# Cross-attention probabilities transposed on VectorE in 32x32 blocks instead of on TensorE

## The diff under test

Quarters 0 to 62 are turned on VectorE right behind their normalization: 16 instructions, each of which takes 32 partitions with 4 batches x 32 columns of the probabilities, turns the four 32x32 blocks, and writes them to the mirrored place in `pt`, in another 32 partitions where the block is off the diagonal. TensorE's four transposes and ScalarE's copy of them are left to the last quarter (63). VectorE then signals `xp_sb` itself.

```diff
+SQ = 32
+LAST = 8 * GROUPS - 1
@@ ScalarE, quarter
-                if back:
-                    act.wait_ge(xt_mm, c)
+                if back and not front:
+                    act.wait_ge(xt_mm, 1)
                     nc.scalar.copy(pt[:, 0, :], TX[:, :]).then_inc(xp_sb, 1)
@@ VectorE, quarter
                     dve.wait_ge(xs_rcp, 2 * c + 2)
                     nc.vector.tensor_tensor(scb, scb, rinv[:, 0:HB].unsqueeze(2).broadcast_to((P, HB, P)), ALU.mult)\
                         .then_inc(xs_norm, 1)
+                    if not (isinstance(c, int) and c == LAST):
+                        turn_blocks(c)
+
+            def turn_blocks(c):
+
+                dve.wait_ge(xs_norm, c + 1)
+                for i in range(P // SQ):
+                    for j in range(P // SQ):
+                        ins = nc.vector.transpose(
+                            pt[j * SQ:(j + 1) * SQ, 0, :].rearrange("p (b q) -> p b q", b=HB)[:, :, i * SQ:(i + 1) * SQ],
+                            scb[i * SQ:(i + 1) * SQ, :, j * SQ:(j + 1) * SQ])
+                ins.then_inc(xp_sb, 1)
```

## What the kernel has to compute

```python
h_q = (x @ w_q.T).reshape(b, lq, H, DH)
h_k = (key_value_states @ w_k.T).reshape(b, lk, H, DH)
h_v = (key_value_states @ w_v.T).reshape(b, lk, H, DH)
score = jnp.einsum('bqhd,bkhd->bhqk', h_q, h_k)
score = score + position_bias[None]
m = attention_mask[:, None]
score = jnp.where(m, score, -jnp.inf)
score = jax.nn.softmax(score, axis=-1)
score = jnp.where(m, score, 0.0)
attn = jnp.einsum('bhqk,bkhd->bqhd', score, h_v).reshape(b, lq, H * DH)
out = attn @ w_out.T
```

## Where the time went without the edit

| what | value |
|---|---|
| median of three runs | 1076.91 us |
| the profiled execution's own time | 1077.66 us |
| its span in the trace | 1075.9 us |
| busy TensorE matmul / weight load | 1048.7 us (97%) / 873.7 us (81%) |
| busy VectorE / ScalarE / GpSimd | 507.1 us (47%) / 409.3 us (38%) / 144.9 us (13%) |
| granted TensorE clock, mean | 0.997 |
| chain that ended last | TensorE 86%, ScalarE 7%, VectorE 6% |
| share of the transposes (L1171) in that chain | 3% |

### Its profile

One profiled execution on the slowest core, in us unless ns is written; L12 is line 12 of the kernel. 1 busy time (PEld: TensorE's weight loads), 2 busy tenths in 40 slices (PEclk: granted clock), 3 DMA queues, 4 the chain that ended last, 5 costly groups with the idle time before them and its releaser, 6 DMA issues.

```text
span 1075.9 us, 16234 instructions
## 1 busy us (share of the span) xinstructions
PE 1048.7 (97%) x5660; PEld 873.7 (81%) x5660; DVE 507.1 (47%) x1771; ACT 409.3 (38%) x1212; POOL 144.9 (13%) x127
## 2 busy tenths in 40 slices
PE   8998998999999999999999999999999999999996
PEld 7876776788888888888888888888888888888884
DVE  8248888755441544154415441544254415442436
ACT  3137777553333333333333333333333333333241
POOL 1603213341000000000000000000000000000000
PEclk9999999999999999999999999999999999999999
DMA  7101101122210221022102210221022102200002
GB/s 251 59 20 40 50 11 41 40 80 66 56 36 13 65 62 30 12 63 61 39 2 63 61 39 2 63 61 39 2 63 61 39 2 63 61 0 1 1 2 78
DMA packets 33000, 48.41 MB, mean 45 GB/s; under 512 B 5056, under 2 KB 12224, under 8 KB 32960
## 3 DMA queue, kind: packets, MB, share of 16 engines
q1 hardware_dynamic: 30096, 46.67, 14.5%
q10 hardware_dynamic: 2864, 1.22, 0.4%
HBM read 45.78 MB, written 2.10 MB: 44 GB/s over the span
## 4 chain that ended last, share of the span: by engine, by line
PE 86%; ACT 7%; DVE 6%; issue 0%; DMA 0%; SPq 0%; DVEq 0%
PE bank L965 24%; PE bank L967 23%; PE bank L966 23%; PE bank L1198 6%; PE bank L1187 5%; ACT sc L456 5%; PE bank L1171 3%; DVE sc L760 1%; DVE r_q L782 1%; ACT kt L407 1%; PE bank L973 1%; ACT pt L418 1%; DVE st L611 0%; PE bank L1242 0%; PE bank L1261 0%
## 5 line engine op out<-in xcount | busy, mean ns | idle before, releaser
L818 DVE TENSOR_TENSOR r_o<-bank,r_o 128x512 fp32r<-128x512 f32 x64 | 44.2, 691 | 400.5 <-ACT r_o L521 400.5
L304 POOL TENSOR_TENSOR bm<-maskb,pb 128x512 f32<-128x512 bf16 x64 | 75.0, 1172 | 739.3 <-DVE nmx L827 718.4
L507 ACT COPY qt<-bank 128x512 f32<-128x512 f32 x64 | 37.6, 587 | 296.8 <-PE bank L967 296.8
L526 ACT ACTIVATE sc<-sc,nmx 128x128 f32<-128x128 f32 x256 | 99.8, 391 | 63.7 <-DVE nmx L827 63.7
L965 PE MATMUL bank<-r_q,r_c 128*128 128x512 f32 x256 | 106.6, 416 | 0.0
L965 PE MATMUL bank<-r_c,r_a 128*128 128x512 f32 x256 | 106.0, 414 | 0.0
L965 PE MATMUL bank<-r_x,r_a 128*128 128x512 f32 x256 | 99.7, 390 | 1.5 <-ACT vals L433 0.8
L965 PE MATMUL bank<-r_q,r_o 128*128 128x512 f32 x256 | 100.1, 391 | 1.1 <-DVE r_o L818 1.0
L967 PE MATMUL bank<-r_q,r_c 128*128 128x512 f32 x256 | 100.7, 393 | 0.0
L967 PE MATMUL bank<-r_c,r_a 128*128 128x512 f32 x256 | 100.5, 392 | 0.0
L966 PE MATMUL bank<-r_q,r_c 128*128 128x512 f32 x256 | 100.4, 392 | 0.0
(11 more groups left out here) (161 smaller groups left out, 1920.0 us busy)
## 6 DMA issues: line engine op xcount, KB each, us to landing
ring<-in_xv SPq DMA_DIRECT2D x32, 256.0 KB, 2.8
ring<-in_xq SPq DMA_DIRECT2D x32, 256.0 KB, 3.0
ring<-in_xk SPq DMA_DIRECT2D x32, 256.0 KB, 2.7
ring<-in_xo SPq DMA_DIRECT2D x32, 256.0 KB, 3.0
ring<-in_ctx_t SPq DMA_DIRECT2D x8, 256.0 KB, 2.6
pb<-in_pos SPq DMA_DIRECT2D x32, 64.0 KB, 2.3
out_x<-acc SPq DMA_DIRECT2D x8, 256.0 KB, 2.0
vals<-in_conv_w SPq DMA_DIRECT2D x2, 768.0 KB, 8.9
```

What stands on the lines that cost most here:

```text
L304: nc.gpsimd.tensor_tensor(bm[:, q % 2, :, :], maskb[:, HB * n:HB * n + HB, :], pb[:, h, :].unsqueeze(1).broadcast_to((P, HB, P)), ALU.add)\
L507: nc.scalar.copy(qt[:], J0[:, :]).then_inc(xq_sb, 1)
L526: nc.scalar.activation(t, t, ACT.Exp, scale=-1.0, bias=nmx[:, 0, b:b + 1], accum_out=sums[:, 0, b:b + 1]).then_inc(xs_exp, 1)
L818: nc.vector.tensor_tensor(r_o[:, 1, :], TX[:, :], r_o[:, 0, :].bitcast(F32), ALU.subtract)\
```

## Timing with the edit

New time over old: 0.9869, so faster.

The changed kernel takes 1063.32 us (1062.64 to 1064.13), the kernel before in the same runs 1077.31; the ratio is 0.9869, 95% interval 0.9855 to 0.9883. It is faster by 14 us, where 25 were forecast, and lies above the forecast range.

What follows compares the result with a forecast made beforehand. The prediction took TensorE to bound the kernel in the cross-attention. Its sum was 1076.9 - 27.7 (transposes off the path) + 3 (delay at the start) = 1052.2 us; predicted 1052 us, range 1047 to 1060.

Steps and rivals of the forecast that it cites:

- The gain, forecast at 0.44 us a quarter: Cross-attention: TensorE's four transposes of the probabilities leave the chain of waits in 63 quarters, 63 x 0.44 = 27.7 us.
- ScalarE's copy of the turned tile was off the path: Cross-attention: ScalarE's copy of the transposed probabilities goes too; no one waits for it, so no gain was counted.
- The price of the transposes, forecast at 3.4 to 4.5 us a quarter: VectorE, behind the normalization: 16 transposes of 32x128 numbers, estimated from score reductions of 0.28 us, one every 0.21 us.
- The room in a steady quarter, 7.4 us: From normalization to the next quarter's product with the values: 7.9 us, 7.4 after TensorE has become shorter.
- The feared way to a slower kernel, 0.6 us for each transpose: VectorE's 16 transposes take 9.6 us, 2.2 beyond the room, in 63 quarters: about 1188 us; chance of slower 0.08.
- The busiest quarter of a group: Quarter where VectorE also splits four value weights: it idles 5.30 us ahead of its next eviction, 4.9 after the change.
- The first quarter, forecast as a loss of 3 us: At the start, VectorE's transposes push back row tiles that TensorE wants at once: about 3 us lost, once.
- That VectorE delays TensorE nowhere but in the first quarter: VectorE stays off the path in the steady part; the only loss in the sum is 3 us at the start.

## Looking back

### Why the forecast had the direction right and the size wrong

The main cause of the measured outcome: TensorE bounds the kernel, and taking its four transposes out of a quarter shortens each steady quarter from 13.28-13.31 us to 12.80-12.81 us; about 15 us of what that brings are given back, some 12 of them in two places (the first quarter and the last group) where VectorE's in-order program puts its 5.05 us of transposes ahead of work that TensorE is about to wait for, and some 3 behind the value splits of seven quarters. Quarters are counted from 0. With a plain copy in place of the transposes the kernel took 1048.5 us, against 1063.3 with them and 1077.3 before; with the first quarter alone put back on TensorE it took 1056.8; with three quarters of the 63 (0, 60 and 61) put back it took 1051.8. With only quarters 0 and 60 turned on VectorE and all others on TensorE as before it took 1091.0, so these two alone made it about 13 us slower.

- **The gain, forecast at 0.44 us a quarter from the chain of waits: right, a little small.** A steady quarter became 0.48 to 0.50 us shorter. That ScalarE's copy of the turned tile was off the path fits this: TensorE's waits before list none for it, and the gain is hardly more than the transposes' own 0.44 us.
- **The price of the transposes, forecast at 3.4 to 4.5 us a quarter: too low.** They take 5.05 us. The estimate went by VectorE's score reductions, which are 0.28 us long and overlap, 0.21 us apart; the transposes are 0.303 us long and 0.316 us apart. The Trainium skill, page "VectorE: DVE Perf Modes", section "The TRN2 errata — SBUF-src ops pay a fixed extra latency per instruction", says that an instruction with its source in SBUF pays a fixed extra latency, and gives (N+151)/0.96 ns for an fp32 addition, checked at N of 512 and 2048; for N = 128 that is an estimated 291 ns. The measured 303 ns of a transpose lies 4% above it; how much of that is fixed cost, no run here shows.
- **The room in a steady quarter, 7.4 us from the normalization to the product with the values: right in most, with luck in five.** Most quarters of the trace after have 7.3 to 7.4 us. In five, one in each of five groups, the normalization came late and only 5.4 us were left, 0.3 to 0.4 us more than the transposes took. TensorE waited in none of them, and with the copy in place of the transposes steady quarters took the same 12.80 us. The feared way to a slower kernel, 0.6 us for each transpose, didn't come about (0.303 us).
- **The busiest quarter of a group, in which VectorE was said to keep 4.9 us up to its next eviction: too tight for the real price.** The transposes' 5.05 us don't fit, and it is not the eviction that TensorE waits for but the last value split ahead of it. Six of the seven quarters behind four value splits took 13.17 to 13.21 us, against 12.80 with the copy, and the first of them 13.55: some 3 us in all, where the forecast had nothing.
- **The first quarter, forecast as a loss of 3 us, with no working given: the mechanism was right, the size was half.** The row tiles came 5.15 us late, TensorE idled 4.98 us, and then its granted clock was 0.50 (1.2 GHz) for most of the time in which it turned the 16 row tiles, which took 3.39 us instead of 1.74. Less the 0.44 us of its own transposes, that is 6.2 us; putting this quarter back brought 6.5 us.
- **That VectorE delays TensorE nowhere but in the first quarter, so that the sum has no term for the end of the loop: this is the step that failed.** The room was read from quarters in the middle of the loop. In the last group VectorE adds four statistics to the four output additions, and TensorE has no value projection there: its interval is 11.3 us, not 13.3. Behind quarter 60's transposes TensorE waited 3.8 us for the eviction of the attention, where it had waited 0.5 us before; its granted clock fell to 0.50 for about 6 us, in which 14 matmul spacings took 6.1 us instead of 3.2; and the interval became 16.96 us instead of 11.30. This unforeseen 5.7 us, with the 3 us missed in the first quarter and the 3 us behind the value splits, less 2 to 3 us of extra gain in the steady quarters, is about 9 of the 11 us between forecast and result.

Putting quarter 60 alone back (beside quarter 0) brought only 1.7 us more, as the wait moved to the next quarter, where the centring of the rows stands behind the transposes of quarter 61; with that one put back too, it was gone and 3.4 us more were gained. What is left against the copy, 1051.8 to 1048.5, fits the quarters behind value splits (about 3 us in the trace) and TensorE's own transposes of quarters 60 and 61 (about 1 us), less 0.7 us by which the first product started earlier than with the copy.

### What to carry to other kernels

When work moves from the engine that bounds a kernel to one with idle time, the steady state tells only the gain; look for the loss in the prologue, the epilogue and each unrolled or special iteration, by asking at each of them what stands behind the new work in that engine's order and who waits for it. Moving the work for those few iterations back can be worth as much as the change itself: three of 63 brought 11.5 us here, where the change had brought 14. The price of a small instruction can be taken from another of its length, as 0.28 us was near 0.303 here; its spacing can't, unless both overlap in the same way (0.21 us against 0.316).

### What the runs showed of the hardware

- VectorE turned a 32x128 fp32 tile (four 32x32 blocks, source and destination mostly in different partition quarters) in 0.303 us, one every 0.316 us, so that four full 128x128 matrices took 5.05 us; TensorE's share for the same four was 0.44 us of its chain.
- Two waits of TensorE cost more than their length here: behind 3.8 us and 5.0 us of idling the granted clock was 0.50 for some microseconds, which added 2.9 us and 1.7 us. With quarters 0 and 60 put back, two waits of 2.0 us together were also followed by a lower granted clock (0.75 over 6 us).
